# Attention scores of two heads in two halves of the array's rows, with maxima and exponentials over pairs of PSUM banks

## The edit

The six terms of a head now lie on rows 0 to 47 of one half of the array for the pair's first head and on rows 64 to 111 for its second, with the maxima's three rows behind each (51 rows in use). The two heads' matmuls go to the two banks of a pair, one after the other, with one semaphore count for both. One reduction gives both heads' maxima from the pair, and one exponential reads both banks. Three bank pairs serve scores and shifted scores in one ring; transposed maxima and layer outputs have one bank of their own. Every stage has its own slot (8 instead of 4), the rows of ones are set by one memset of VectorE, and no zeros are needed. Stage 0 is filled partly through DRAM as well; every gather and every write of maxima is two DMAs, one for each half.

```diff
-TERMS_Q = [0, 1, 2, 0, 1, 0]
-TERMS_K = [0, 0, 0, 1, 1, 2]
+TERMS_Q = [1, 2, 0, 0, 0, 1]
+TERMS_K = [0, 0, 0, 1, 2, 1]
...
-MAX_ROW = P - 3
+HALF = P // 2
+SHIFTED_ROWS = TERM_ROWS + 3
...
+PLACED_BY_SP = 8
+PLACED_BY_POOL = 2
...
-RING = 4
-T_BANKS = 3
-
-DRAIN_AT = ALL_STEPS - LEAD + 3
+PAIR_BUFFERS = 3
+MISC, SUMS = 2 * PAIR_BUFFERS, 2 * PAIR_BUFFERS + 1
...
+def pair_uses():
+
+    kinds = []
+    for at in range(-LEAD, ALL_STEPS):
+        if shifted_step(at) is not None:
+            kinds.append("shifted")
+        if score_step(at) is not None:
+            kinds.append("score")
+    return kinds
...
+        def pair_at(n):
+            first = 2 * (n % PAIR_BUFFERS)
+            return banks[:, first:first + 2, :]
...
+        def rows_of(h, rows):
+            return slice(HALF * h, HALF * h + rows)
+
+        def terms_of(side, part):
+            return [term for term, n in enumerate((TERMS_Q, TERMS_K)[side]) if n == part]
+
+        def place(queue, side, part, h, done):
+
             queue.wait_ge(part_ready[0][part], (side + 1) * PIECES[0])
-            for term in terms[which]:
-                queue.dma_start(qk_slot[HD * term:HD * term + HD, 0, side, :, :, :].rearrange("r u h c -> r (u h) c"),
-                                parts[0:GH * HD, 0, side, part, :]).then_inc(done, 16)
-
-        flat_slot = [qk_slot[:, n, :, :, :, :].rearrange("p s u h c -> p (s u h c)").bitcast(fp32) for n in range(SLOTS)]
+            for term in terms_of(side, part):
+                first = HALF * h + HD * term
+                queue.dma_start(qk_slot[first:first + HD, 0, side, :, :], parts[2 * HD * h:2 * HD * h + 2 * HD, 0, side, part, :]) \
+                    .then_inc(done, 16)
...
+            def spread(b, side, part):
+
+                terms = terms_of(side, part)
+                step = terms[1] - terms[0] if len(terms) > 1 else 1
+                sp.wait_ge(part_ready[b][part], (side + 1) * PIECES[b])
+                src = parts[:, b, side, part:part + 1, :].to_broadcast([P, len(terms), SEQ])
+                sp.dma_start(qk_scr[b, side, terms[0]:terms[-1] + 1:step].rearrange("t g h r u c -> (g h r u) t c"), src) \
+                    .then_inc(spread_done[b][side][part], 16)
+
+            def gather_side(m, side, first, rows):
+
+                b, g = divmod(m, GROUPS)
+                for h in range(2):
+                    row = HALF * h + HD * first
+                    sp.dma_start(qk_slot[row:row + HD * rows, m, side, :, :].rearrange("p u c -> p (u c)"),
+                                 qk_scr[b, side, first:first + rows, g, h].rearrange("t r u c -> t r (u c)")) \
+                        .then_inc(gather_done[m], 16)
 
             def gather(m):
+                b = m // GROUPS
                 for side in range(2):
+                    for part in range(3):
+                        sp.wait_ge(spread_done[b][side][part], 16)
+                    gather_side(m, side, 0, TERMS)
...
-            sp.wait_ge(setup_g, SETUP_CONST)
-            sp.wait_ge(first_zeros, ZERO_FIRST)
-            one_rows(0, ZERO_FIRST)
-
-            for side, part, which in ((0, 0, slice(0, 3)), (0, 1, slice(1, 2)), (1, 0, slice(2, 3)),
-                                      (0, 2, slice(0, 1)), (1, 1, slice(1, 2)), (1, 2, slice(0, 1))):
-                place(sp, side, part, gather_done[0], which)
-
-
-            spreads = [(0, 5, 1), (0, 3, 2), (0, 0, 3), (1, 0, 3), (1, 3, 2), (1, 5, 1)]
-            for side, at, k in spreads:
-                spread(0, side, at, k)
+            sp.wait_ge(ones_set, 1)
+
+            spread(0, 0, 0)
+            spread(0, 0, 1)
+            spread(0, 1, 0)
+            spread(0, 0, 2)
+            place(sp, 1, 1, 0, gather_done[0])
+            for h in range(2):
+                place(sp, 1, 2, h, gather_done[0])
+            sp.wait_ge(spread_done[0][1][0], 16)
+            gather_side(0, 1, 0, 3)
+            for part in range(3):
+                sp.wait_ge(spread_done[0][0][part], 16)
+            gather_side(0, 0, 0, TERMS)
+            spread(0, 1, 1)
+            spread(0, 1, 2)
             gather(1)
-            for zeros in late_zeros:
-                sp.wait_ge(zeros, 1)
-            one_rows(ZERO_FIRST, SLOTS)
...
-                    sp.dma_start(qk_slot[MAX_ROW:P, m % SLOTS, 0, u, :, :].rearrange("p h (t c) -> p (h t) c", t=TILES),
-                                 max_t[:, n % 2, :]).then_inc(mrow_done[n % 2], 16)
+                    for h in range(2):
+                        row = HALF * h + TERM_ROWS
+                        sp.dma_start(qk_slot[row:row + 3, m, 0, u, :].rearrange("p (t c) -> p t c", t=TILES),
+                                     max_t[3 * TILES * h:3 * TILES * h + 3 * TILES, n % 2, :]).then_inc(mrow_done[n % 2], 16)
                 if at in SPREAD_AT:
-                    for part in range(3):
-                        sp.wait_ge(part_ready[1][part], 2 * PIECES[1])
-                    spread(1, *spreads[SPREAD_AT.index(at)])
+                    spread(1, *SPREADS[SPREAD_AT.index(at)])
...
+            def pair_of(kind):
+
+                n = next(pair_numbers)
+                assert PAIR_KINDS[n] == kind
+                if n < 2:
+                    pe.wait_ge(qk_read[1], 2 * (n + 1))
+                elif n == 2:
+                    pe.wait_ge(w_read, 2)
                 else:
+                    pe.wait_ge(read[PAIR_KINDS[n - PAIR_BUFFERS]], PAIR_BEFORE[n - PAIR_BUFFERS] + 1)
+                return pair_at(n)
...
+            def shifted_scores(step):
 
                 m, u, c = unit_of(step)
-                bank = t_bank("shifted")
+                pair = pair_of("shifted")
                 if c == 0:
                     n = m * PAIRS + u
-                    pe.wait_ge(mrow_done[n % 2], (n // 2 + 1) * 16)
-                pe.matmul(bank, qk_slot[:, m % SLOTS, 1, u, h, P * c:P * c + P],
-                          qk_slot[:, m % SLOTS, 0, u, h, :], start=True, stop=True).then_inc(t_full, 1)
-
-            def scores(step, h):
+                    pe.wait_ge(mrow_done[n % 2], (n // 2 + 1) * 32)
+                for h in range(2):
+                    rows = rows_of(h, SHIFTED_ROWS)
+                    mm = pe.matmul(pair[:, h, :], qk_slot[rows, m, 1, u, P * c:P * c + P], qk_slot[rows, m, 0, u, :],
+                                   start=True, stop=True)
+                mm.then_inc(t_full, 1)
+
+            def scores(step):
 
                 m, u, c = unit_of(step)
-                if m == 0 and u == 0 and c == 0:
-                    pe.wait_ge(placed_by_pool, PLACED_BY_POOL * 16)
+                pair = pair_of("score")
                 if u == 0 and c == 0:
-                    pe.wait_ge(gather_done[m % SLOTS], (GATHERS_BEFORE[m % SLOTS] + 2 * (m // SLOTS)) * 16)
-                pe.matmul(r_ps[:, ring_bank("score"), :], qk_slot[0:MAX_ROW, m % SLOTS, 0, u, h, P * c:P * c + P],
-                          qk_slot[0:MAX_ROW, m % SLOTS, 1, u, h, :], start=True, stop=True).then_inc(s_full, 1)
+                    if m == 0:
+                        pe.wait_ge(placed_by_pool, PLACED_BY_POOL * 16)
+                    pe.wait_ge(gather_done[m], (4 if m else PLACED_BY_SP) * 16)
+                for h in range(2):
+                    rows = rows_of(h, TERM_ROWS)
+                    mm = pe.matmul(pair[:, h, :], qk_slot[rows, m, 0, u, P * c:P * c + P], qk_slot[rows, m, 1, u, :],
+                                   start=True, stop=True)
+                mm.then_inc(s_full, 1)
...
-            def exp(step, h):
+            shifted_pairs = pairs("shifted")
+
+            def exp(step):
                 m, u, c = unit_of(step)
-                act.wait_ge(t_full, 2 * step + h + 1)
-                if u == 0 and h == 0 and m >= 2:
+                act.wait_ge(t_full, step + 1)
+                if u == 0 and m >= 2:
 
                     act.wait_ge(pv_done, (m - 2) * TILES + c + 1)
-                act.activation(probs[:, m % 2, c, u, h, :], next(shifted_banks), ACT.Exp, scale=SCALE) \
+                act.activation(probs[:, m % 2, c, u, :, :], next(shifted_pairs), ACT.Exp, scale=SCALE) \
                     .then_inc(p_ready, 1)
...
-                for h in range(2):
-                    dve.wait_ge(s_full, 2 * step + h + 1)
-                    dve.tensor_reduce(neg_max[:, n % 3, h, c:c + 1], r_ps[:, next(score_banks), :],
-                                      AX.X, ALU.max, negate=True).then_inc(s_read, 1)
-
-            for n in range(ZERO_FIRST):
-                dve.memset(flat_slot[n], 0.0).then_inc(first_zeros, 1)
+                dve.wait_ge(s_full, step + 1)
+                dve.tensor_reduce(neg_max[:, n % 3, :, c], next(score_pairs), AX.X, ALU.max, negate=True).then_inc(s_read, 1)
+
+            two_ones = float(np.array([0x3F803F80], np.uint32).view(np.float32)[0])
+            dve.memset(qk_slot[:, :, 1, :, :].bitcast(fp32), two_ones).then_inc(ones_set, 1)
...
-                    exp(step, 0)
```

(153 more changed lines are left out.)

81 lines of the change are left out of this document (31 added, 50 removed).

## What the kernel has to compute

```python
def attn(x, wq, wk, wv, wo):              # x: 16 x 512 x 128, 16 heads of 8
    xq = rope(x @ wq.T); xk = rope(x @ wk.T); xv = x @ wv.T
    scores = einsum('bqhd,bkhd->bhqk', xq, xk) / sqrt(8)
    probs = softmax(scores, axis=-1)
    return einsum('bhqk,bkhd->bqhd', probs, xv) @ wo.T
x = layernorm(x + attn(x, wq, wk, wv, wo))
x = layernorm(x + x @ sign(weight).T)
```

## Baseline

| what | before |
|---|---|
| time, median of 3 runs | 138.28 us |
| profiled execution: its own time | not recorded apart; the timed runs took 137.71, 138.28 and 140.21 us |
| profiled execution: span, first to last instruction | 137.5 us (cores 134.8 to 137.5) |
| PE busy | 123.5 us, 90% |
| DVE busy | 99.5 us, 72% |
| ACT busy | 89.8 us, 65% |
| POOL busy | 35.7 us, 26% |
| chain that ended last | PE 68%, DMA 12%, DVE 9% |

### One profiled run, no edit

The page is one execution under the profiler, slowest core; times in us unless marked ns, Lnnn a source line. Parts: engine busy times, 40 slices in busy tenths (PEclk is TensorE's granted clock), DMA queues, the critical chain, the costliest instruction groups (busy, mean ns, idle before and its releaser), DMA issues.

```text
span 137.5 us, 2018 instructions; the slowest of 8 cores (134.8 to 137.5 us)
## 1 busy us (share of the span) xinstructions
PE 123.5 (90%) x633; PEld 46.4 (34%) x633; DVE 99.5 (72%) x172; ACT 89.8 (65%) x193; POOL 35.7 (26%) x107
## 2 busy tenths in 40 slices
PE   7798999179795999999999999999999999999760
PEld 2465475023321233233332233334443324222240
DVE  5669969659994489888898988989769989100251
ACT  3024569206974478678687767868679869888272
POOL 8139884902202020201202021020202620200022
PEclk9999999856998699999999999999999999999997
DMA  3950285200386022002002101200300020000002
GB/s 97 216 152 33 76 242 151 80 2 5 106 279 190 2 48 72 5 11 105 2 0 75 44 5 24 92 2 2 95 26 0 5 80 2 0 7 0 0 0 76
DMA packets 7057, 8.28 MB, mean 60 GB/s; under 512 B 1082, under 2 KB 5818, under 8 KB 7046
## 3 DMA queue, kind: packets, MB, share of 16 engines
q1 hardware_dynamic: 6630, 7.75, 19.6%
q10 hardware_dynamic: 288, 0.26, 0.8%
q0 software_dynamic: 128, 0.13, 0.3%
HBM read 4.33 MB, written 3.28 MB: 55 GB/s over the span
## 4 chain that ended last, share of the span: by engine, by line
PE 68%; DMA 12%; DVE 9%; SPq 4%; ACT 2%; issue 1%; POOLq 1%; POOL 1%; DVEq 0%
PE o_ps L503 23%; PE t_ps L480 18%; PE r_ps L490 16%; DVE neg_max L786 6%; DMA qk_slot<-max_t 4%; DMA qk_slot<-ones 3%; DMA wq<-wq_t 3%; DMA qk_scr<-parts 3%; PE r_ps L480 2%; SPq L369 2%; SPq L351 2%; PE r_ps L528 2%; PE r_ps L575 1%; PE t_ps L575 1%; PE r_ps L519 1%
## 5 line engine op out<-in xcount | busy, mean ns | idle before, releaser
L786 DVE TENSOR_REDUCE neg_max<-r_ps 128x1 f32<-128x512 f32 x128 | 79.3, 683 | 14.7 <-PE r_ps L490 13.4
L654 ACT ACTIVATE probs<-t_ps 128x512 f32<-128x512 f32 x116 | 60.5, 601 | 16.0 <-PE t_ps L480 15.5
L490 PE MATMUL r_ps<-qk_slot 125*128 125x512 bf16 x128 | 49.0, 400 | 0.7 <-DMA qk_slot<-qk_scr 0.5
L480 PE MATMUL t_ps<-qk_slot 128*128 128x512 bf16 x116 | 44.9, 390 | 1.2 <-DMA qk_slot<-max_t 1.2
L503 PE MATMUL o_ps<-probs,v_slot 128*32 128x512 f32 x256 | 34.6, 618 | 0.0
L911 POOL CAST max_parts<-neg_max 128x8 bf16<-128x8 f32 x16 | 3.0, 190 | 71.0 <-DVE neg_max L786 71.0
L480 PEld LDWEIGHTS t_ps<-qk_slot 128*128 128x128 bf16 x116 | 11.3, 98 | 28.6 <-ACT probs L654 18.3
L490 PEld LDWEIGHTS r_ps<-qk_slot 125*128 125x128 bf16 x128 | 12.7, 100 | 14.0 <-issue 1.8
L714 ACT COPY max_t<-r_ps 24x128 bf16<-24x128 bf16 x16 | 4.1, 253 | 11.1 <-PE r_ps L511 11.1
L503 PEld LDWEIGHTS o_ps<-probs,v_slot 128*32 128x32 f32 x256 | 5.3, 109 | 14.1 <-ACT probs L654 8.4
L814 DVE RECIPROCAL rcp<-t_ps 128x16 f32<-128x16 f32 x2 | 0.5, 254 | 12.1 <-PE t_ps L631 12.1
(11 more groups left out here) (86 smaller groups left out, 102.6 us busy)
## 6 DMA issues: line engine op xcount, KB each, us to landing
qk_slot<-qk_scr SPq DMA_DIRECT2D x14, 192.0 KB
qk_scr<-parts SPq DMA_DIRECT2D x2, 384.0 KB, 5.1
qk_scr<-parts SPq DMA_DIRECT2D x2, 288.0 KB, 3.4
x_all<-x_t SPq DMA_DIRECT2D x2, 256.0 KB, 5.0
cos_sin<-rope_tab SPq DMA_DIRECT2D x2, 256.0 KB, 5.4
qk_scr<-parts SPq DMA_DIRECT2D x2, 256.0 KB, 3.7
qk_scr<-parts SPq DMA_DIRECT2D x2, 192.0 KB, 3.1
qk_slot<-parts SPq DMA_DIRECT2D x8, 32.0 KB
```

The source lines that it names most:

```text
L480: pe.matmul(bank, qk_slot[:, m % SLOTS, 1, u, h, P * c:P * c + P], qk_slot[:, m % SLOTS, 0, u, h, :], start=True, stop=True).then_inc(t_fu ...
L490: pe.matmul(r_ps[:, ring_bank("score"), :], qk_slot[0:MAX_ROW, m % SLOTS, 0, u, h, P * c:P * c + P], qk_slot[0:MAX_ROW, m % SLOTS, 1, u, h ...
L654: act.activation(probs[:, m % 2, c, u, h, :], next(shifted_banks), ACT.Exp, scale=SCALE) \
L786: dve.tensor_reduce(neg_max[:, n % 3, h, c:c + 1], r_ps[:, next(score_banks), :], AX.X, ALU.max, negate=True).then_inc(s_read, 1)
```

## On the chip

Slower: a run takes 4.8% more time than it did.

The changed kernel takes 144.4 us (median of 4 runs, 144.3 to 145.1) against 138.0 us before: ratio 1.0475, 95% interval 1.0443 to 1.0507. It is 4.8% slower. The profiled execution took 144.33 us; its slowest core spans 142.5 us.

What follows compares the result with a forecast made beforehand. TensorE, pacing 47 to 115 us, would no longer bound; the loop through the shared ring would, at 2.65 us per two steps. 138.3 - 5.5 (loop) - 1 (drain) + 2 (front) = 133.8 us, between 128.5 and 139.5.

Steps and rivals of the forecast that it cites:

- the two halves of the array run at once: Loop's score matmuls: eight cost what four did, 0.9 us instead of 1.8; TensorE needs 1.9 to 2.0 us per two steps.
- the shared ring of three bank pairs: Loop: score pair waits for the exponential two ring uses before; values block stands in TensorE's way; 2.65 us per two steps.
- The size of that loop: Two steps: block 1.03, shifted pair 0.35, exponential 1.0, score pair 0.25, given as 2.65 us; saves 5.5 us in all.
- The joined consumers: Loop: wider maximum 1.15 to 1.2 us, 2.35 for two steps (683 ns per 512 before); wider exponential 0.95 to 1.05 us.
- The front: Before the loop: first scores near 22.5 us instead of 18.73, lead steps end near 33 instead of 31; net 2 us lost.
- The clock: TensorE's clock: the prediction names no change in it and gives it no cost.
- the drain: End of the kernel: about 1 us saved.
- the strongest way to a slower kernel: Halves do not overlap, loop near 3.0 us, late start: about 144 us; chance 0.20 for slower by over 2%.

## Afterwards

### Why the prediction was wrong

The prediction was 133.8 us, 4.2 us faster than before, and the kernel took 144.4, 6.4 us slower. The main cause of the loss is the late first stage, with the low TensorE clock that follows it: with that stage's data there early, the kernel took 139.35 us. The loop that was to pay for the late start gained nothing, and the start lost three times what was allowed for it.

- **That the two halves of the array run at once** was right. A pair of matmuls takes 0.23 us from start to start, as one did before (0.22), and TensorE's busy share of the span fell from 90 to 78%.
- **That the loop would then be bounded by the shared ring of three bank pairs** was right as a mechanism. Values block, shifted pair, exponential and score pair follow one another, because a score pair waits for the exponential three uses of the ring before it (the prediction says two) and the values block stands between. With half of each exponential left out, two steps fell from 2.83 to 2.43 us; with half of each maximum left out they stayed at 2.83.
- **The size of that loop** was the first failed step: 2.65 us forecast (its four terms give 2.63), 2.83 to 2.86 measured, against 2.85 before. The score pair was put at 0.25 us and has 0.39 on the chain, since what counts behind the exponential is the whole duration of its matmuls and not the distance between starts. Hand-overs of 0.02 to 0.05 us between the four pieces were not counted and make 0.1; the exponential has 1.03 for 1.0. Of 5.5 us forecast for the loop, none came: twelve double steps took 35.4 us, 0.3 more than before. The saving of 0.2 us was a small difference of two sums, and these terms used it up.
- **The joined consumers** saved about nothing, where two maxima were to take 2.35 us and the profile's mean of 683 ns for each of four made 2.73 of the old ones. In the loop, two maxima of 1024 took 2.45 us, four of 512 only 2.48; two exponentials of 1024 took 1.94, four of 512 took 2.06. With single banks put back, and the halves of the array kept, two steps took 2.61 us and the kernel 140.9 us. The pairs and their ring cost 3.5 us.
- **The front** was the second failed step: a net loss of 2 us was forecast. The first scores came at 24.18 us (22.5 was said, 18.73 before): to the landing of a spread the forecast added too little for the gathers, the last of which took 4.1 us to land and was the last of eight DMAs that one queue issued in turn from 14.41 to 20.64 us. The lead steps were to end near 33 us and the first shifted scores came at 36.95, and the first values block came 6.7 us late. With stage 0's slot filled early from a constant the kernel took 139.35 us, about 5 us less.
- **The clock** was put at nothing, and it is a large part of why the front cost so much. TensorE stood idle from 20.5 us until the gather landed at 24.05, and then had the 1.2 GHz level: an input layer took 2.07 us instead of 1.03, three times between the first score steps. From the first scores to the first transposed maxima went 8.6 to 9.1 us on the eight cores; with the early fill, where that idle time and that low clock are absent, 6.5. On the slowest core the clock stayed low, but for short stretches, until about 57 us, with two steps at 4.2 us; a core of the same execution whose clock came back at 48 us lost 2.7 us less in those steps. With filler matmuls in the idle time and in nine steps behind it, and the data as late as ever, the kernel took 142.3 us. The Trainium skill, page "TensorE: Matmul & The Clock Gate", section "HAM oscillation — how this bites in real kernels", describes such a fall behind a wait for a DMA; the trace agrees, with 3.7 us of waiting for the gather, near whose end the clock falls. Before the change there was such a wait as well, 3.8 us for the rows of ones, but it came at 24.5 us, behind the input layers. The clock fell there too and was back at about 33.5 us.
- **That the drain would gain about 1 us** was about right, and hid a gain that was not forecast: the delay shrank from 7.1 us at the seventeenth values block to 5.0 at the end. About 1.3 us of these 2.1 came in the steps with layer outputs, where TensorE's spare time takes in extra work.
- The price given for the strongest way to a slower kernel, 144 us, was near the time by luck: its mechanism (halves that do not overlap, a loop near 3.0 us) is not what happened.

Open: how the 5 us of the front divide between late data and clock over the whole kernel. Up to the first transposed maxima the early fill gives back 2.3 us by earlier scores and 2.5 by the clock; behind that the two runs, 5 and 2 us, overlap. Open too is the second stretch of low clock, from about 37 us on: it is there with the early fill as well (from about 31), and before the change the clock fell a second time on only one core of eight. That TensorE, with half of its score matmuls' time gone, now waits between the lead steps may be the cause; no run tests it. And no run tells whether it is the width of the consumers or the three shared buffers that ties TensorE in the loop.

### What to carry to other kernels

When one engine's work is halved, add up the loop that remains with each matmul's whole duration, and look at how many buffers let it overlap with its consumer: with three double-width buffers TensorE was tied to a whole exponential, with seven single ones and half-width exponentials it was not. The Trainium skill says on the page "TensorEngine Tiling (Array Packing)", section "PSUM Bottleneck", that tiling speeds up TensorE but not the emptying of PSUM; here the trace agrees, with a loop of 2.83 us although the score matmuls take half the time. Look at the engine that comes next as well: with single banks the loop stopped at 2.61 us, where four maxima take VectorE about 2.5. And price an idle stretch of TensorE in the front by what the matmuls behind it cost at the lower clock, not by its length alone.

### What the runs showed of the hardware

- Once at 1.2 GHz, TensorE did not leave it soon, though it was busy: from 42 to 54 us core 7 was busy 5.49 and 5.50 of each 6 us, and the clock stayed at 0.50. Core 0 of the same execution, busy 5.73 of 6 us from 42 to 48, had it back at 48.
- A consumer of 1024 PSUM elements is hardly cheaper than two of 512 back to back: VectorE 1.22 us against 1.24, ScalarE 0.97 against 1.03. The means of the profile before (683 and 601 ns) hide this: they are longer than the distance from one to the next in the loop, 620 and 515 ns, as neighbours overlap.
- In the loop TensorE had waits and kept the high clock: from 80 to 100 us core 7 was busy 15.03 of 20 us, at a clock of 1.00.
- Two matmuls of 512 columns in two halves of the array's rows (51 rows each) took 0.39 us together, as long as one, and the next two began 0.23 us after them.
